# Graph attention with residual and layer norm: queries made per visit from stored columns of x, residual and biases summed by PE, output rows collected by ScalarE

## What was changed

The prologue no longer makes q rows and residual rows. It stores the transposed x (which it makes for the projection anyway) as columns, `x_columns`. In each visit SP loads the columns of the visit's 128 nodes twice: as `xw`, from which PE makes the queries of chunk c+2 (bias by a product with ones, then two products with `wq`), which ACT and DVE split into three bf16 parts; and as `xr`, which PE adds to the output rows by products with a scaled identity, together with the output bias. ACT copies the finished rows out of PSUM, and its accumulator gives their sum, where DVE added the residual. The order of the calls in `visit` is changed on PE, ACT and DVE.

```diff
             def project(t):
...
-                    for kh in range(2):
-                        last = nc.tensor.matmul(bank[6 + t.par][:, j * D:(j + 1) * D],
-                                                xT[:, t.par, (2 * j + kh) * P:(2 * j + kh + 1) * P],
-                                                wq[:, kh], start=(kh == 0), stop=(kh == 1))
...
+            def queries(k):
+
+                pe.wait_ge(yy_rdy, k.plus(-R3).at())
+                pe.wait_ge(mlT_cp, k.at())
+                pe.wait_ge(xw_in[k.slot], k.landed())
+                pe.nop(nofuse=True)
+                nc.tensor.matmul(WFA, ones_b[0:3, :], bq3[:, :], start=True, stop=False)
+                for kh in range(2):
+                    last = nc.tensor.matmul(WFA, xw[:, k.slot, kh], wq[:, kh], start=False, stop=(kh == 1))
+                last.then_inc(q_mm, 1)
...
             def finish_mm(p):
...
-                nc.tensor.matmul(WFB, tT[:, 0:P], wa[:, 0], start=True, stop=False)
-                nc.tensor.matmul(WFB, tT[:, P:2 * P], wa[:, 1], start=False, stop=True).then_inc(y_mm, 1)
+                pe.wait_ge(xr_in[p.slot], p.landed(16, 1))
+                pe.nop(nofuse=True)
+                nc.tensor.matmul(WFB, ones_b[0:3, :], ba3[:, :], start=True, stop=False)
+                for kh in range(2):
+                    nc.tensor.matmul(WFB, tT[:, kh * P:(kh + 1) * P], wa[:, kh], start=False, stop=False)
+                for kh in range(2):
+                    last = nc.tensor.matmul(WFB[:, kh * P:(kh + 1) * P], xr[:, p.slot, kh], rdiag[:, :],
+                                            start=False, stop=(kh == 1))
+                last.then_inc(y_mm, 1)
...
 # ACT, prologue: query_part, store_q and store_res are gone
+            def store_columns(t, node):
+                act.wait_ge(x_Tc, t.done(credit=2))
+                act.dma_start(bass.AP(xT_dram.tensor, node, [[NX, P], [P * NX, 2], [1, 2 * P]]),
+                              xT[:, t.par].rearrange("p (a n) -> p a n", a=2)).then_inc(xT_out[t.par], 16)
...
 # ACT, loop
+            def query_high(k):
+
+                act.wait_ge(q_mm, k.at())
+                act.wait_ge(q_edge, k.plus(-R3).at(NQ))
+                nc.scalar.activation(qs[:, k.slot, 0], WFA, ACT.Copy).then_inc(q_hi, 1)
+
+            def query_middle(k):
+                act.wait_ge(q_rest, k.at())
+                nc.scalar.activation(qs[:, k.slot, 1], q_left[:, :], ACT.Copy).then_inc(q_mid, 1)
+
+            def collect(p):
+
+                act.wait_ge(y_mm, p.at())
+                act.wait_ge(fin_done, p.plus(-R3).at())
+                act.wait_ge(out_done, p.plus(-R3).at(32))
+                nc.scalar.activation(yy[:, p.slot], WFB, ACT.Copy, accum_out=ln[:, p.slot, 5:6]).then_inc(yy_rdy, 1)
...
 # DVE, loop
-            def residual(p):
-                v.wait_ge(y_mm, p.at())
-                v.wait_ge(xr_in[p.slot], p.landed(16, 1))
-                v.wait_ge(out_done, p.plus(-R3).at(16))
-                v.tensor_tensor(yy[:, p.slot], xr[:, p.slot], WFB, ALU.add).then_inc(yy_rdy, 1)
+            def query_rest(k):
+
+                v.wait_ge(q_hi, k.at())
+                v.wait_ge(q_low, k.plus(-1).at())
+                v.tensor_tensor(q_left[:, :], WFA, qs[:, k.slot, 0], ALU.subtract).then_inc(q_rest, 1)
+
+            def query_low(k):
+                v.wait_ge(q_mid, k.at())
+                v.wait_ge(q_rest, k.at())
+                v.tensor_tensor(qs[:, k.slot, 2], q_left[:, :], qs[:, k.slot, 1], ALU.subtract).then_inc(q_low, 1)
```

More of the change, by code:

```diff
@@ L167, in gnn_program @@
         kvs = on_kv(2, 4748, [P, 2, 2, 2 * D])
-        res = on_kv(2, 6796, [P, 2, 2, D]) if 6796 + 1024 <= SLOT else on_kv(1, 6700, [P, 2, 2, D])
-        assert 2 * T + 3 * SM <= 2700 and 6796 <= SLOT and SM <= 300 and 6700 + 1024 <= SLOT
+        assert 2 * T + 3 * SM <= 2700 and 6796 <= SLOT and SM <= 300
         ident = sb("ident", [P, P])
@@ L219, in gnn_program @@
         mlT = sb("mlT", [H, R3, 2 * P])
-        xr = sb("xr", [P, R3, D])
+        xw = sb("xw", [P, R3, 2, P])
+        xr = sb("xr", [P, R3, 2, P])
+        rdiag = sb("rdiag", [P, P])
+        q_left = sb("q_left", [P, D])
+        ones_b = sb("ones_b", [P, P], BF16)
+        bq3 = sb("bq3", [3, D], BF16)
+        ba3 = sb("ba3", [3, D], BF16)
+        row_pick = sb("row_pick", [P, 3])
+        split = sb("split", [3, 3, D])
+        split_b = sb("split_b", [3, 2, D], BF16)
         qs = sb("qs", [P, R3, 3, D], BF16)
@@ L269, in gnn_program @@
         kv_out = [sem("kv_out0"), sem("kv_out1")]
[L270 to L277, removed]
+        xT_out = [sem("xT_out0"), sem("xT_out1")]
         idx_in = [sem(f"idx_in{b}") for b in range(R3)]
-        q_in = [sem(f"q_in{b}") for b in range(R3)]
+        xw_in = [sem(f"xw_in{b}") for b in range(R3)]
         xr_in = [sem(f"xr_in{b}") for b in range(R3)]
@@ L312, in gnn_program @@
         q_used = event("q_used", NQ)
+        q_mm = event("q_mm")
+        q_hi = event("q_hi")
+        q_rest = event("q_rest")
+        q_mid = event("q_mid")
+        q_low = event("q_low")
         tail_rdy = event("tail_rdy")
@@ L396, in _, with load_edges @@
             sp.wait_ge(pads_in, 256)
[L397 to L402, removed]
+            def load_edges(c, s):
                 first = sp.value_load(base_i[0:1, bass.ds(s, 1)], min_val=0, max_val=EP - RW)
                 second = sp.snap(first + 1)
-                rows = sp.value_load(query_i[0:1, bass.ds(s + 2, 1)], min_val=0, max_val=N * QW)
                 sp.wait_ge(q_used, c.plus(-R3).at(NQ))
@@ L412, in load_chunk, with columns, load_nodes @@
                     .then_inc(idx_in[c.slot], 16)
-                sp.wait_ge(q_edge, c.plus(-R3).at(NQ))
+            def columns(at):
+                return bass.AP(xT_dram.tensor, at, [[NX, P], [P * NX, 2], [1, P]])
+            def load_nodes(c, s):
+                at = sp.value_load(query_i[0:1, bass.ds(s + 2, 1)], min_val=0, max_val=N)
+                sp.wait_ge(q_mm, c.plus(-R3).at())
                 sp.nop(nofuse=True)
-                sp.dma_start(qs[:, c.slot].rearrange("p k d -> p (k d)"), rows1(q_dram, rows)).then_inc(q_in[c.slot], 16)
+                sp.dma_start(xw[:, c.slot], columns(at)).then_inc(xw_in[c.slot], 16)
             def load_residual(c, s):
-                rows = sp.value_load(res_i[0:1, bass.ds(s + 2, 1)], min_val=0, max_val=N * D)
+                at = sp.value_load(query_i[0:1, bass.ds(s + 2, 1)], min_val=0, max_val=N)
                 sp.wait_ge(yy_rdy, c.plus(-R3).at())
                 sp.nop(nofuse=True)
-                sp.dma_start(xr[:, c.slot], rows1(res_dram, rows)).then_inc(xr_in[c.slot], 16)
+                sp.dma_start(xr[:, c.slot], columns(at)).then_inc(xr_in[c.slot], 16)
             def carry_sums(c, s):
@@ L450, in _ @@
             for k in range(R3):
-                load_chunk(Chunk(0, k), k)
+                load_edges(Chunk(0, k), k)
+            sp.wait_ge(zeros_in, 16)
+            for k in range(2):
+                sp.wait_ge(xT_out[k], 16 * (PL + 2 - k))
+            for k in range(R3):
+                load_nodes(Chunk(0, k), k)
             with sp.Fori(0, n) as i:
@@ L454, in _ @@
                     c = Chunk(i, b)
-                    load_chunk(c.plus(R3), R3 * i + b + R3)
+                    load_edges(c.plus(R3), R3 * i + b + R3)
+                    load_nodes(c.plus(R3), R3 * i + b + R3)
                     carry_sums(c, R3 * i + b)
@@ L520, in _ @@
             pool.wait_ge(zero_rdy, 1)
[L521 to L524, removed]
+            pool.dma_start(bass.AP(xT_dram.tensor, N, [[NX, P], [P * NX, 2], [1, P]]),
+                           zero_rows.rearrange("p (a n) -> p a n", a=2)).then_inc(zeros_in, 16)
             after(pool.iota(grid[:, :], pattern=[[-1, G]], base=0, channel_multiplier=1,
@@ L550, in _ @@
             after(pool.tensor_copy(ident_b[:, :], ident[:, :]))
-            for of in (query_i, res_i, out_i, last_i, row_i):
+            for of in (query_i, out_i, last_i, row_i):
                 after(pool.memset(of[0:1, 0:2], 0))
@@ L560, in _ @@
             after(pool.tensor_copy(base_i[0:1, :], tabs[0:1, 1]))
-            after(pool.tensor_scalar(query_i[0:1, 2:SM + 2], nb_t[0:1, :], float(QW), None, ALU.mult))
-            after(pool.tensor_scalar(res_i[0:1, 2:SM + 2], nb_t[0:1, :], float(D), None, ALU.mult))
+            after(pool.tensor_copy(query_i[0:1, 2:SM + 2], nb_t[0:1, :]))
             after(pool.tensor_scalar(base_t[0:1, :], nb_t[0:1, :], float(N - P), float(D), ALU.min, ALU.mult))
@@ L570, in _ @@
             after(pool.tensor_scalar(nbw_t[:, :], nb_t, float(P), None, ALU.add))
+            after(pool.memset(ones_b[:, :], 1.0))
+            for j in range(3):
+                after(pool.tensor_scalar(row_pick[:, j:j + 1], thr[:, 1:2], float(j), None, ALU.is_equal))
+            pool.wait_ge(fold_cp, 4)
+            after(pool.tensor_scalar(rdiag[:, :], ident[:, :], skc[:, 4:5], None, ALU.mult))
```

(192 more changed lines are left out.)

27 lines of the change are left out of this document (9 added, 18 removed).

## The program it belongs to

```
# x (12500, 256) f32, 200000 edges (src, dst) sorted by dst, 8 heads of 32
k = einsum('nhd,hde->nhe', heads(x @ Wk.T + bk), rel_att)
q = heads(x @ Wq.T + bq)
v = einsum('nhd,hde->nhe', heads(x @ Wv.T + bv), rel_msg)
score = einsum('ehd,ehd->eh', q[dst], k[src]) * rel_pri / sqrt(32)
attn = softmax of score over the edges of each dst
agg = segment_sum(v[src] * attn, dst)
trans = agg @ Wa.T + ba
a = sigmoid(skip)
out = layernorm(x + trans * a + x * (1 - a))      # eps 1e-5
```

## Baseline

| what | value |
|---|---|
| median of 3 runs | 2332.42 us (2329.74 to 2336.32) |
| profiled execution | 2328.48 us, span 2326.6 us |
| granted PE clock, mean | 0.968 |
| PE busy, whole span | 2150.2 us (92%) |
| DVE busy | 2058.1 us (88%) |
| ACT busy | 1054.8 us (45%) |
| POOL busy | 1544.9 us (66%), of it gathers 1497.1 us (1575, mean 951 ns) |
| PE / DVE / ACT / POOL busy in 640 to 1500 us | 798.75 / 796.93 / 419.55 / 651.35 of 860 us |
| the same stretch | granted clock 0.99, DMA 83% busy, 249 GB/s |
| POOL idle before gathers there, by "issue" | 203.8 us in 669 waits |
| chain that ended last | POOL 37%, PE 35%, issue 16%, DMA 8%, DVE 3% |

### Its profile

The page is one execution under the profiler, slowest core; times in us unless marked ns, Lnnn a source line. Parts: engine busy times, 40 slices in busy tenths (PEclk is TensorE's granted clock), DMA queues, the critical chain, the costliest instruction groups (busy, mean ns, idle before and its releaser), DMA issues.

```text
span 2326.6 us, 53836 instructions
## 1 busy us (share of the span) xinstructions
PE 2150.2 (92%) x12384; PEld 1480.5 (64%) x12384; DVE 2058.1 (88%) x4715; ACT 1054.8 (45%) x3213; POOL 1544.9 (66%) x1663
## 2 busy tenths in 40 slices
PE   7999959999999999999999999999999999999996
PEld 5666636666666666666666666666666666666665
DVE  7776749999999999999999999999999999999996
ACT  2333334444444444444444444444444444444443
POOL 8000057777777777777777777777777777777772
PEclk9999979999999999999999999999999999999998
DMA  6777768888888888888888888888888888888883
GB/s 192 258 255 261 253 201 247 247 250 247 247 248 249 249 250 250 249 248 248 250 247 247 247 250 248 249 249 249 249 247 250 248 247 248 251 247 249 249 246 112
DMA packets 290564, 565.69 MB, mean 243 GB/s; under 512 B 70358, under 2 KB 176883, under 8 KB 290529
## 3 DMA queue, kind: packets, MB, share of 16 engines
q0 software_dynamic: 126848, 415.04, 60.2%
q1 hardware_dynamic: 122161, 92.62, 12.5%
q10 hardware_dynamic: 41536, 57.82, 7.2%
HBM read 464.81 MB, written 102.24 MB: 244 GB/s over the span
## 4 chain that ended last, share of the span: by engine, by line
POOL 37%; PE 35%; issue 16%; DMA 8%; DVE 3%; POOLq 1%; ACT 0%; DVEq 0%; SPq 0%; ACTq 0%
POOL kv L600 37%; PE bank L761 10%; DMA kv<-kv_rows,src_l 7%; PE bank L657 7%; PE bank L731 5%; PE bank L661 4%; PE bank L778 2%; PE bank L779 2%; PE bank L717 1%; PE bank L771 1%; PE bank L647 1%; PE bank L701 1%; DVE tn L1332 1%; DVE tu L1307 1%; DVE kv L1342 0%
## 5 line engine op out<-in xcount | busy, mean ns | idle before, releaser
L600 POOL DMA_INDIRECT kv<-kv_rows,src_l x1575 | 1497.1, 951 | 737.5 <-issue 464.0
L761 PE MATMUL bank<-kv,onehot 128*128 128x264 f32 x3150 | 785.8, 398 | 4.0 <-DVE kv L1349 0.9
L761 PEld LDWEIGHTS bank<-kv,onehot 128*128 128x128 f32 x3150 | 593.3, 195 | 134.5 <-issue 30.8
L1257 DVE TENSOR_TENSOR prod<-kv,bank 128x512 f32<-128x512 f32 x840 | 530.4, 640 | 146.1 <-DMA kv<-kv_rows,src_l 105.2
L731 PE MATMUL bank<-qs,onehotT 128*128 128x256 bf16 x4725 | 635.9, 277 | 3.1 <-DVE prod L1257 3.1
L731 PEld LDWEIGHTS bank<-qs,onehotT 128*128 128x128 bf16 x4725 | 432.2, 99 | 133.2 <-issue 46.6
L1264 DVE TENSOR_REDUCE score<-prod 128x32 f32<-128x1024 f32 (+1 forms) x420 | 472.6, 1146 | 0.1
L1342 DVE TENSOR_TENSOR kv<-kv,bank 128x1024 f32<-128x1024 f32 (+1 forms) x420 | 472.2, 1146 | 0.3 <-ACT bank L992 0.3
L972 ACT ACTIVATE onehot<-bank 128x512 f32<-128x512 f32 (+1 forms) x420 | 235.4, 561 | 231.9 <-PE bank L701 231.7
L1024 ACT ACTIVATE yy<-yy,ln 128x256 f32<-128x256 f32 x107 | 64.2, 600 | 505.5 <-DVE ln L1374 505.5
L981 ACT ACTIVATE onehotT<-bank 128x512 bf16<-128x512 f32 (+1 forms) x420 | 231.4, 552 | 0.9 <-PE bank L717 0.9
(11 more groups left out here) (211 smaller groups left out, 2121.4 us busy)
## 6 DMA issues: line engine op xcount, KB each, us to landing
kv<-kv_rows,src_l POOLq DMA_INDIRECT x1575, 3.8
kv_rows<-kv ACTq DMA_DIRECT2D x49, 512.0 KB, 2.8
qs<-q_rows SPq DMA_DIRECT2D x105, 192.0 KB
q_rows<-kv ACTq DMA_DIRECT2D x49, 384.0 KB, 3.3
sum_rows<-acc SPq DMA_DIRECT2D x105, 132.0 KB
result<-yy SPq DMA_DIRECT2D x107, 128.0 KB
last_rows<-yy SPq DMA_DIRECT2D x107, 128.0 KB
xr<-res_rows SPq DMA_DIRECT2D x105, 128.0 KB, 3.5
```

The source lines that it names most:

```text
L600: pool.indirect_dma_start(out=kv[:, c.slot, g, 0:2 * D], out_offset=None, in_=kv_dram, in_offset=bass.IndirectOffsetOnAxis(ap=src_l[:, c.s ...
L761: last = nc.tensor.matmul(ps_agg[:, 0:WC], onehot[:, g], kv[:, c.slot, g, D:D + WC], start=(g == 0), stop=(g == G - 1))
L1257: v.tensor_tensor(prod[:, q // 2 % 2, g0 % 4:g0 % 4 + gn], kv[:, k.slot, g0:g0 + gn, 0:D], ps_q[(k.slot * NQ + q) % 3][:, 0:gn * D].rearra ...
```

## A guess before measuring

PE was taken to bound the visits, POOL close behind: 17.2 + 1.9 + 2.1 + 0.1 = 21.3 us each, +273 us over 105 visits. Less 88 us of prologue, about +175 us gave 2505 us, range 2400 to 2580 us.

## On the chip

Change in run time: +3.7%.

The changed kernel takes 2419.43 us (median of 4 runs, 2414.91 to 2421.93) against 2333.02 us before: ratio 1.0368, 95% interval 1.0346 to 1.039, or 86 us slower. Its profiled execution took 2420.48 us, with a span of 2418.7 us.

A forecast was written before the change was run, and what follows sets the result against it.

The forecast's parts named there:

- Prologue: Before the visits: without query projection, three-part split and DVE residual, a tile costs about 3.85 us; 88 us saved over 49 tiles.
- Added PE work: In each visit: two f32 query products, two short residual products and two bf16 bias products add close to 1.9 us.
- The new wait: Before each visit's first aggregate: PE stands about 2.1 us until ScalarE, after collecting, normalizing and copying, makes the second exponential.
- PE sets the pace: In the visit loop: PE, busy 17.4 of 18.7 us a visit, sets the time, with POOL close behind.
- 1.4 us of room: In each visit: 17.2 us of PE work and 0.1 us of gaps, set against 18.7 us a visit before.
- its own terms, 273 - 88: Whole kernel: +273 us over 105 visits less 88 us in the prologue, given as about +175 us.
- The strongest other side: Visit loop: ScalarE's chain hides under PE, old gaps go; 19.1 us a visit, about 2285 us; faster had chance 0.13.

## Looking back

### Why the prediction had the side right and the size wrong

**The main cause.** The kernel became slower because the new order of ScalarE's calls puts the second exponential (`weight_columns`) behind the collecting of the output rows (`collect`). PE's first aggregate needs that exponential and stands right behind the product whose result is collected (`finish_mm`), so PE stands idle for 1.90 us in every visit, 79.8 us in the 42 visits between 640 and 1500 us. With that one call put back behind the first exponential, and all else of the change kept, the kernel took 2247.3 us instead of 2419.4 us: 172 us, 1.62 us a visit. It is then 3.5% faster than before the change (ratio 0.965, 0.9634 to 0.9666). With the call moved half of the way, the wait was 0.93 us and the kernel took 2312.5 us.

**Prologue: right.** The prediction took 88 us off, by the share of PE's time that the query projection had. The first visit starts 89.7 us earlier (339.1 to 249.4 us). About 84 us of this are the tiles (5.60 us a tile before, 3.87 us after); the rest is a shorter start of the first visit, which the prediction did not have.

**Added PE work: right in sum, but it was not what cost.** The prediction added 1.9 us a visit. In one visit of the kernel with the call put back, the query products and their bias run from 1016.04 to 1017.31 us (1.27 us), and the bias and residual products of the output add about 0.65 us (0.21 + 0.44, start to start): 1.92 us. That the sum fits is in part luck: the two residual products together took 0.44 us, where 0.4 us each was forecast, and a bias product 0.21 us instead of 0.12.

**The new wait: right.** 2.1 us were forecast, as the sum of the durations of ScalarE's calls; 1.90 us were measured. In the visit looked at, the calls overlap at their ends and take 1.64 us together (1001.88 to 1003.52 us), and 0.26 us more pass between PE's last product and the first call and between the last call and PE's aggregate. The forecast had neither, and the two partly cancel.

**Failed step: "PE sets the pace".** The sum started from 17.2 us of PE work a visit, close to PE's busy time (17.4 us of 18.7 us), and counted all work added to PE beyond 1.4 us of room as time. It did see that POOL's gathers filled 18.7 us of a visit too, and made nothing of it. POOL set the pace: in the middle of the loop its gathers and the issue gaps between them filled 855 of 860 us, 15 gathers a visit at 1.25 us. PE waited on what POOL paced, and part of that waiting lay inside its busy time. Two more f32 products in every visit of the old kernel, about 0.97 us from start to start, left it at 2333.6 us (ratio 1.0015, 1.0005 to 1.0025). The Trainium skill, Perfetto Trace Analysis, Identifying the Most-Contended Engine, says that the busy share of matmuls "is not a good measure of how close you are to roofline". This trace agrees that it hides room: the 0.97 us of work raised PE's busy time by 0.49 us.

The size of the error follows. The changed visit has 20.54 us, of which 1.90 us are the wait, so PE's work and small gaps are 18.6 us; less the added 1.9 us that leaves 16.7 us, where the prediction had used 17.3 (17.2 of work and 0.1 of gaps). With the wait, mis-sized by 0.2 us, that is the 0.8 us by which 21.3 us a visit was too long. The visit before took 18.84 us, not 18.7. So PE had 18.84 - 16.7 = 2.1 us of room a visit and not 1.4: the growth was 1.9 + 1.9 - 2.1 = 1.7 us and not 2.6 us, and over 105 visits this is 95 us too much. One other kernel tests the 16.7 us, which is itself worked out from the changed one: with the call moved half of the way, 16.7 + 1.92 + 0.93 gives 19.55 us, and 19.53 us was measured. The prediction said +175 us, where its own terms, 273 - 88, give +185 us; the slip brought it 10 us nearer. +86 us was measured.

**What the wait hid.** Without it the visit is at POOL's floor again: 18.92 us, against 18.84 us before the change. A gather takes 958 ns in that kernel, where it took 950 ns before (both in 640 to 1500 us); over 15 gathers that is 0.12 us and covers the difference, and why it is longer was not looked into. Taking the residual and bias products out of this kernel gave only 3 us (2244.2 against 2247.3 us) and the same 18.92 us. So the added PE work is paid from PE's slack, as long as nothing waits behind it. Little of that slack is left: PE's work is about 18.6 us a visit now, 0.3 us below the floor. That POOL is the floor rests on its full occupancy in the four kernels with visits of 18.8 to 18.9 us and on the two trials in which PE's work was raised and lowered; a kernel with fewer gathers was not run. DVE is a weaker candidate: it was 93% busy before, but it stood 44.2 us in that stretch waiting for gathered rows to land. No run took work off DVE. The Trainium skill, DMA: Bandwidth & Descriptors, Latency and other measured facts, puts the first byte of a DMA issued by GpSimd at about 1 us and names descriptor emission as the reason. The trace does not show the time to the first byte; POOL's record of one gather, 0.95 us, is of that size, and 0.30 us pass between two.

**The strongest other side.** It had ScalarE's chain hidden under PE work and gave 2285 us. The chain was not hidden, but the kernel with the call put back shows that the rest of that case would have come out even better, by 38 us, for the same reason: a visit grew by 0.08 us instead of 0.4 us, and the prologue gave slightly more.

### What to carry to other kernels

When engines run hand-ordered streams, look in each stream for a call that waits for an engine's latest result and stands ahead of a call which that same engine needs next; here one line of order cost 1.6 us of each of 105 visits and turned a gain of 3.5% into a loss of 3.7%. Before adding work to a busy engine, add up busy time, issue gaps and waits of every engine in the steady stretch: the one whose busy time and own issue gaps fill it is the first candidate for what sets the pace, here at 76% busy, and the slack of the others can be larger than their idle time. A forecast of a new wait should start from the floor that the pacing engine sets, and from starts of calls, not from the sum of busy times.

### What the runs showed of the hardware

- PE ran at 98% busy (841.34 of 860 us) and yet did not set the time: taking products of 0.65 us (start to start) out of each visit lowered its busy time by 0.45 us a visit ((841.34 - 821.06) us over 45.5 visits) and left the visit at 18.92 us.
- POOL's record of one gather averaged 950 to 958 ns in 640 to 1500 us of all six kernels, with 0.3 us between two, while the DMA engines were 77% to 83% busy.
- ScalarE's calls overlap at their ends: a normalization (0.59 us) and a onehotT copy (0.58 us) took 0.97 us from the start of the first to the start of the call behind them.
- The mean granted clock of the kernel before was 0.968 and of the changed one 0.987; in 1500 to 2240 us it was 0.96 against 1.00. In the kernel before PE had slack, and no run tried what the lower clock costs.
